# Four-block kernel on eight cores: the projections of both attentions as single fp32 products of unsplit weights, and the first pair's work in another order

## Chip, cores and metric

The program runs on the 8 cores of one Trainium2 chip, one batch element of 512 tokens to a core, with nothing exchanged between them. The metric is the device time of the slowest core in microseconds (us), the median of several runs.

## What is computed

```python
x = x + attn_a(layernorm(x))   # 16 heads of 64, rotary + Fourier encoding on q and k, softmax over 512 keys
x = x + ffn(layernorm(x))      # binarised weights, 128 -> 512 -> 128, gelu
x = x + attn_b(layernorm(x))   # 16 heads of 8, chunks of 128 tokens, plus attention to chunk means
x = x + ffn(layernorm(x))
# in attn_a:
qkv = x @ w_qkv.T
q = q * cos + rotate_half(q) * sin + (fourier @ w_fproj.T + b_fproj)     # k likewise
out = softmax(q k^T / 8) v ; return out @ w_out.T + b_out
```

x is 8 x 512 x 128 in fp32; the weights are the same on every core.

## The kernel before

Each engine has its own program, written out by hand with semaphores. Tokens lie on partitions in four tiles of 128.

**First attention** (`first_attention`): the 16 heads go in 8 pairs, a pair to a step. A step has four units, one to 128 queries. For a unit, PE forms scores in one orientation (`score`, L672), DVE takes their negated maxima (`maxima`, L1027), PE adds these (`shift`, L641) to the scores that it forms again in the turned orientation from split operands (`all_products`, three fp16 products, L658), ACT takes the exponentials in PSUM (`exps`, L835) and their fp16 high part (`probs_hi`, L843), DVE the low part (`probs_lo`, L1035), and PE multiplies by the values (`values`, L698 to L700). The turned scores have two buffers. DVE divides (`normalise`, L1042, L1044), PE turns the heads (`turn_out`, L713), and from step 4 on multiplies by the output weights of the first four pairs (`project_out`, L723).

Step g also prepares the pairs to come. PE projects query and key of pair g+2 and the values of pair g+1. An fp32 product is replaced by three fp16 ones (`three_products`, L73 to L75): x and each weight are a high and a low half. `act_weights` (L265) and `dve_weights` (L271) split the weights of a pair, `act_later` and `dve_later` (L313, L318, L333) those of the second attention. The rotation of pair g+2: DVE multiplies by cos (`times_cos`, L1010), ACT copies the projection to SBUF (`copy_full`, L851), SP moves it by four DMAs into the rows of its rotation partners (`move_partners`, L947), POOL multiplies by sin, adds the Fourier term and sums (`rotate`, L538, L550, L553), ACT takes the high half (`rotated_hi`, L859) and POOL the low half (`rotated_lo`, L561; `value_lo`, L960). Pairs 0 and 1 don't use the DMAs: PE projects their partner rows too, 32 output rows at a time (`project_partners`, L580), and DVE multiplies by sin (L1018). Steps begin on DVE with `times_cos` of the query of pair g+2, on ACT with `rotated_hi` of pair g+1.

The cos, sin and Fourier tables stand twice, once with 1/8 in them for the query. Before step 0 PE issues 12 matmuls that nothing reads (`fill`, L81), and 7 in step 0.

**Second attention** (`after_first_attention`): layer norm by halves, projections by groups of four heads in four copies (`project_items`), `mask_items` on ACT (L1556) and `split_items` on DVE (L1716), and 16 units of scores, maxima, exponentials and values. The projections of the second half lie in its units 0 to 4, the products with the chunk means in units 0 and 5. The feed-forward blocks lie between and behind.

Of the kernel before, what the change touches and what calls it, by code (L numbers as in the profile page):

```python
# [14 lines left out]
P = 128  # L15
# [68 lines left out]
class Norm:  # L84


    def __init__(self, s, x_all, ident, minus_half, turn_to, groups):
# [6 lines left out]
        self.xt_hi = s.sb("xt_hi", [P, BANK], F16)  # L94
        self.xt_lo = s.sb("xt_lo", [P, BANK], F16)
# [63 lines left out]
class Prepare:  # L159


    def __init__(self, nc, ctx, raw, d, x_all, ident, minus_half, wa, wf, wb, turn_bank, four_bank):
# [13 lines left out]
        self.lo_once = s.sb("lo_once", [P, 2, DIM], F16)  # L176
        self.raw_b = {k: s.sb(f"w{k}_b_raw", [P, DIM], F32) for k in "kqv"}
# [7 lines left out]
        self.tables_in = s.sem("tables_in")  # L185
        self.w_first_in = s.sem("w_first_in")
        self.w_second_in = s.sem("w_second_in")
        self.w_rest_in = s.sem("w_rest_in")
        self.later_in = s.sem("later_in")
        self.half_set = s.sem("half_set")  # L190
        self.w_hi_ready = s.sem("w_hi_ready")
        self.w_split = s.sem("w_split")
        self.four_mm = s.sem("four_mm")
        self.four_k_ready = s.sem("four_k_ready")
        self.four_q_ready = s.sem("four_q_ready")
        self.bias_added = s.sem("bias_added")
        self.other_hi_ready = s.sem("other_hi_ready")
        self.alpha_reduced = s.sem("alpha_reduced")
        self.lo_once_ready = s.sem("lo_once_ready")
        self.signs_ready = s.sem("signs_ready")  # L200
        self.lo_spread = s.sem("lo_spread")
        self.bias_scaled = s.sem("bias_scaled")

        self.to_split = []
        for k, t in self.raw_b.items():
            hi, lo = wb[f"{k}_hi"][:], wb[f"{k}_lo"][:]
            if k == "v":
                self.to_split.append((t[:], hi, lo, WSCALE))
            else:
                stacked = lambda x: x.rearrange("p (n c) -> p n c", c=COPIES)  # L210
                self.to_split.append((t[:].unsqueeze(2).to_broadcast([P, DIM, COPIES]), stacked(hi), stacked(lo), BSCALE))
        self.LATER = 16 * (10 + len(self.raw_b))
        self.act_pieces = {1: 0, 2: 1, 3: 2, 4: 3, 5: 4, 6: 5}
        self.dve_pieces = {1: 0, 4: 2, 5: 3, 6: 4}

    def sp_loads(self, sp):
# [4 lines left out]
        for to, name in ((self.fourier, "fourier"), (self.w_four, "w_four"), (self.b_four, "b_four")):  # L221
# [34 lines left out]
    def weights(self, n):  # L256
# [159 lines left out]
def first_attention(nc, ctx, raw, d, x_all, ident, minus_half, banks, wa, wf, wb, f1, between):  # L416
# [147 lines left out]
    def pe_program(pe):  # L564
# [245 lines left out]
        for g in (at(0), at(1)):  # L810
# [8 lines left out]
            if g.at(0):  # L819
                project_v(g)  # L820
# [1167 lines left out]
```

## Time and profile before

| | us |
|---|---|
| median of 3 runs (lowest to highest) | 191.61 (191.12 to 192.42) |
| the profiled execution's own time | 190.8 |
| its span, on its slowest core | 189.0 |
| spans of the eight cores | 186.3 to 189.0 |
| begin of DVE's steps 1 to 5 (its first L1010) | 38.31, 51.36, 64.37, 77.48, 90.18 |
| end of the first attention's steps | about 120 |
| begin of the second attention's units | 147.5 |

The own time is 1.8 us over the span, for what lies around it. PE is busy for 87% of the span, DVE 81%, ACT 72%, POOL 53%; the stages have different limits, so a share over the span doesn't name the bound of one.

### The profile page before, as it was taken

The page shows a single profiled execution, that of the slowest core. Times are in us where ns is not written, and L with a number is a line of the kernel's source. Part 1 is how long each engine was busy: PE and PEld are TensorE (multiplying, and loading weights), DVE is VectorE, ACT ScalarE, POOL GpSimd, SP SyncE. Part 2 cuts the span into 40 slices and gives each one's busy share as a digit, 9 for nine tenths or more (in the row PEclk, how much of TensorE's full clock was granted, in tenths as well). Part 3 has the DMA queues.
Part 4 walks back from the last instruction along what each step waited for, and adds up shares of the span by engine and source line. Part 5 has one row for each costly group of instructions (what it writes and reads, how often), then busy time and mean ns, then how long its engine had stood idle before and what let it go on. Part 6 is the DMA issues. An engine that isn't in the chain of part 4 may idle for free.

```text
span 189.0 us, 6487 instructions; the slowest of 8 cores (186.3 to 189.0 us)
## 1 busy us (share of the span) xinstructions
PE 164.4 (87%) x2671; PEld 117.6 (62%) x2671; DVE 153.3 (81%) x279; ACT 136.8 (72%) x222; POOL 100.4 (53%) x110
## 2 busy tenths in 40 slices
PE   2996899889889799798997989999996899997774
PEld 2731246567467476586776778788685566564464
DVE  3559997999997999999999998865668897787432
ACT  3222539979999999899899995865479377554583
POOL 0208998989968969969899716002311040202320
PEclk9999799999999999999999999999999999999999
DMA  4899304012022031030120000000000000000001
GB/s 105 235 302 312 70 0 99 17 45 73 3 52 66 0 76 42 13 89 17 45 73 2 5 3 3 0 3 0 3 0 0 3 0 0 5 3 0 5 0 56
DMA packets 6605, 8.64 MB, mean 46 GB/s; under 512 B 2032, under 2 KB 3728, under 8 KB 6448
## 3 DMA queue, kind: packets, MB, share of 16 engines
q1 hardware_dynamic: 6432, 7.97, 15.6%
q8 instruction: 21, 0.34, 0.7%
q10 hardware_dynamic: 144, 0.26, 0.5%
q14 instruction: 8, 0.07, 0.1%
HBM read 4.82 MB, written 0.26 MB: 27 GB/s over the span
## 4 chain that ended last, share of the span: by engine, by line
DVE 31%; PE 27%; ACT 18%; issue 15%; DMA 4%; SPq 2%; POOL 1%; DVEq 0%; ACTq 0%
DVE ah_neg_max L1027 8%; ACT m_banks L835 6%; DVE ah_pt_lo L1035 6%; DMA aw_sin<-in_sin 4%; DVE ah_cos_part L1010 4%; PE m_banks L1170 3%; ACT ah_pt_hi L843 3%; DVE aw_w_lo L271 3%; ACT ah_qk_full L851 2%; PE m_banks L1415 2%; PE m_banks L81 2%; PE m_banks L1440 2%; PE m_banks L1426 2%; DVE b_neg_max L1766 1%; PE m_banks L658 1%
## 5 line engine op out<-in xcount | busy, mean ns | idle before, releaser
L1035 DVE TENSOR_TENSOR ah_pt_lo<-m_banks,ah_pt_hi 128x1024 f16<-128x1024 f32 x32 | 39.0, 1219 | 4.5 <-ACT ah_pt_hi L843 4.5
L1027 DVE TENSOR_REDUCE ah_neg_max<-m_banks 128x2 bf16<-128x1024 f32 x32 | 38.9, 1214 | 0.7 <-PE m_banks L672 0.5
L835 ACT ACTIVATE m_banks<-m_banks 128x1024 f32<-128x1024 f32 x32 | 32.7, 1021 | 3.3 <-PE m_banks L641 3.3
L843 ACT ACTIVATE ah_pt_hi<-m_banks 128x1024 f16<-128x1024 f32 x32 | 32.8, 1025 | 0.9
L698 PE MATMUL m_banks<-ah_v_hi,ah_pt_hi 128*128 128x65 f16 x256 | 26.6, 195 | 0.7
L698 PEld LDWEIGHTS m_banks<-ah_v_hi,ah_pt_hi 128*128 128x128 f16 x256 | 23.1, 97 | 5.8 <-issue 4.0
L699 PE MATMUL m_banks<-ah_v_lo,ah_pt_hi 128*128 128x64 f16 x256 | 26.5, 192 | 0.0
L700 PE MATMUL m_banks<-ah_v_hi,ah_pt_lo 128*128 128x65 f16 x256 | 26.4, 193 | 0.0
L550 POOL TENSOR_TENSOR ah_sin_part<-ah_sin_part,aw_four 128x512 f32<-128x512 f32 x15 | 19.2, 1278 | 8.4 <-DVE ah_sin_part L1018 7.5
L699 PEld LDWEIGHTS m_banks<-ah_v_lo,ah_pt_hi 128*128 128x128 f16 x256 | 23.4, 98 | 0.1
L700 PEld LDWEIGHTS m_banks<-ah_v_hi,ah_pt_lo 128*128 128x128 f16 x256 | 23.4, 97 | 0.0
L561 POOL TENSOR_TENSOR ah_rot_lo<-ah_cos_part,ah_rot_hi 128x512 f16<-128x512 f32 x16 | 18.9, 1183 | 5.1 <-ACT ah_rot_hi L859 5.1
L553 POOL TENSOR_TENSOR ah_cos_part<-ah_cos_part,ah_sin_part 128x512 f32<-128x512 f32 x15 | 19.7, 1314 | 1.2
L641 PE MATMUL m_banks<-t_unit,ah_neg_max 64*128 64x256 bf16 x128 | 18.0, 277 | 2.1 <-DVE ah_pt_lo L1035 1.9
L538 POOL TENSOR_TENSOR ah_sin_part<-ah_sin_part,aw_sin 128x512 f32<-128x512 f32 x12 | 16.0, 1331 | 3.6 <-DMA ah_sin_part<-ah_qk_full 3.6
L1579 ACT ACTIVATE b_probs_t<-m_banks 128x512 f32<-128x512 f32 x16 | 9.5, 596 | 9.1 <-PE m_banks L1426 9.1
L672 PE MATMUL m_banks<-ah_rot_hi 64*128 64x512 f16 x64 | 12.4, 385 | 2.5 <-ACT ah_rot_hi L859 1.4
L859 ACT ACTIVATE ah_rot_hi<-ah_cos_part 128x512 f16<-128x512 f32 x16 | 10.0, 627 | 6.0 <-POOL ah_cos_part L553 5.3
L641 PEld LDWEIGHTS m_banks<-t_unit,ah_neg_max 64*128 64x128 bf16 x128 | 6.3, 93 | 12.9 <-issue 7.6
L658 PE MATMUL m_banks<-ah_rot_lo,ah_rot_hi 64*128 64x128 f16 x256 | 12.5, 216 | 0.0
L658 PE MATMUL m_banks<-ah_rot_hi,ah_rot_lo 64*128 64x128 f16 x256 | 12.5, 216 | 0.0
L658 PE MATMUL m_banks<-ah_rot_hi 64*128 64x128 f16 x256 | 12.5, 216 | 0.0
(220 smaller groups left out, 432.6 us busy)
## 6 DMA issues: line engine op xcount, KB each, us to landing
ah_sin_part<-ah_qk_full SPq DMA_DIRECT2D x48, 64.0 KB, 2.1
p_w_raw<-in_w_a SPq DMA_DIRECT2D x1, 1152.0 KB, 10.0
aw_cos<-in_cos SPq DMA_DIRECT2D x2, 256.0 KB, 5.0
aw_sin<-in_sin SPq DMA_DIRECT2D x2, 256.0 KB, 6.5
aw_wo<-in_wo_a SPq DMA_DIRECT2D x1, 512.0 KB, 9.3
p_w_raw<-in_w_a SPq DMA_DIRECT2D x2, 192.0 KB, 6.4
m_x_all<-in_x ACTq DMA_DIRECT2D x1, 256.0 KB, 3.4
p_w_raw<-in_w SPq DMA_DIRECT2D x1, 256.0 KB, 9.4
```

Of the source, the lines that this page charges most:

```text
L550: eng.tensor_tensor(sin_of, sin_of, four[:, which, :], ALU.add).then_inc(sin_steps[which], 1)
L553: eng.tensor_tensor(cos_of, cos_of, sin_of, ALU.add).then_inc(rotated[which], 1)
L561: eng.tensor_tensor(rot_lo[:, g.par(), which, :], cos_part[:, g.par(), which, :], rot_hi[:, g.par(), which, :], ALU.subtract).then_inc(rot ...
L641: done = pe.matmul(turned[:, u % 2, h, :, rows], neg_max[rows, u, h:h + 1].to_broadcast([half, P]), unit[rows, rows].unsqueeze(1).to_broad ...
L658: done = pe.matmul(turned[:, u % 2, h, j, :], of_k[rows, par, 1, j * P:(j + 1) * P], of_q[rows, par, 0, q], start=False, stop=False, skip_ ...
L698: pe.matmul(to[:, 0:HEADCOLS], p_hi, v_hi[:, par, j, h, :], start=(j == 0), stop=False)
L699: pe.matmul(to[:, 0:A_HEAD], p_hi, v_lo[:, par, j, h, :], start=False, stop=False)
L700: done = pe.matmul(to[:, 0:HEADCOLS], p_lo, v_hi[:, par, j, h, :], start=False, stop=(j == TILES - 1))
L835: act.activation(turned[:, u % 2, :, :, :], turned[:, u % 2, :, :, :], ACT.Exp).then_inc(exp_ready, 1)
L843: act.activation(pt_hi[:, u, :, :, :], turned[:, u % 2, :, :, :], ACT.Copy).then_inc(pt_hi_ready, 1)
L1027: dve.tensor_reduce(neg_max[:, u, :], scores[:], AX.X, ALU.max, negate=True).then_inc(max_ready, 1)
L1035: dve.tensor_tensor(pt_lo[:, u, :, :, :], turned[:, u % 2, :, :, :], pt_hi[:, u, :, :, :], ALU.subtract).then_inc(pt_split, 1)
```

## The change

The splitting of the weights of both attentions goes, with its buffers; PE takes the fp32 weights as loaded and one fp32 copy of the transposed x, scaled on ACT (`act_full`). The feed-forward blocks keep their halves. Each table stands once: 1/8 moves into the exponential's scale, the Fourier bias becomes a 33rd row of the product. Loads are reordered. DVE takes the low half of pair 0's values, ACT the signs ahead of step 0, POOL adds the output bias in step 3. Step 0 has an order of its own, and the fills of step 0 and before it go.

```diff
@@ Norm
+    def act_full(self, act, n):
+        act.wait_ge(self.turned, n + 1)
+        act.activation(self.xt_full[:, self.tokens(n)], self.turn_to(n), ACT.Copy,
+                       scale=self.full_scale).then_inc(self.xt_ready, 1)
@@ Prepare.sp_loads
-        for half in range(2):
-            sp.dma_start(wa["cos"][:, half, :], d["cos"][half]).then_inc(self.tables_in, 16)
-            sp.dma_start(wa["sin"][:, half, :], d["sin"][half]).then_inc(self.tables_in, 16)
+        sp.dma_start(wa["cos"][:], d["cos"]).then_inc(self.cos_in, 16)
+        sp.dma_start(wa["sin"][:], d["sin"]).then_inc(self.sin_in, 16)
         sp.dma_start(self.w_raw[:, 1, :], d["w_a"][:, 1, :]).then_inc(self.w_second_in, 16)
+        sp.dma_start(self.w1t_raw[:], d["w1t"]).then_inc(self.w2t_in, 16)
+        sp.dma_start(self.w2t_raw[:], d["w2t"]).then_inc(self.w2t_in, 16)
+        sp.dma_start(self.w_raw[:, 2:4, :], d["w_a"][:, 2:4, :]).then_inc(self.w_third_in, 16)
+        sp.dma_start(self.w_raw[:, 4:A_PAIRS, :], d["w_a"][:, 4:A_PAIRS, :]).then_inc(self.w_rest_in, 16)
@@ add_rotation
+        added = four_bank if n == 0 and which == 1 else four[:]
-        eng.tensor_tensor(sin_of, sin_of, four[:, which, :], ALU.add).then_inc(sin_steps[which], 1)
+        eng.tensor_tensor(sin_of, added, sin_of, ALU.add).then_inc(sin_steps[which], 1)
@@ project, project_partners, project_v
-            three_products(pe, projected(g, kind), w_hi[:, a, kind, :], w_lo[:, a, kind, :], xt_hi[:],
-                           xt_lo[:]).then_inc(ready, 1)
+            pe.matmul(projected(g, kind), w_raw[:, a, kind * P:(kind + 1) * P], xt_full[:], start=True,
+                      stop=True).then_inc(ready, 1)
...
+            for own, other in partner_rows:
+                of_w = w_raw[:, a, slice(kind * P + other.start, kind * P + other.stop, 2)]
+                done = pe.matmul(to[own:own + quarter, :], of_w, xt_full[:], start=True, stop=True,
+                                 skip_group_check=True)
...
-                done = three_products(pe, projected(g, V)[:, t * P:(t + 1) * P], xt_hi[:, x], xt_lo[:, x],
-                                      w_hi[:, a, V, :], w_lo[:, a, V, :])
+                done = pe.matmul(projected(g, V)[:, x], xt_full[:, x], w_raw[:, a, V * P:(V + 1) * P], start=True,
+                                 stop=True)
@@ PE, step 0
+        def first_step():
+            g, nxt, later = at(0), at(1), at(2)
+            unscored(g, 0)
+            score(g, 2)
+            by_heads(g, 1)
+            query(later)
+            unscored(g, 2)
+            values(g, 0)
+            key(later)
+            score(nxt, 0)
+            project_v(nxt)
+            by_heads(g, 3)
+            values(g, 1)
@@ ACT and DVE, every step
-            if g.number + 4 < A_PAIRS:
-                prep.act_weights(act, g.number + 4)
-            if g.number in prep.act_pieces:
-                prep.act_later(act, prep.act_pieces[g.number])
+            if g.at(6):
+                prep.act_biases(act)
...
-            if g.number + 4 < A_PAIRS:
-                prep.dve_weights(dve, g.number + 4)
-            if g.number in prep.dve_pieces:
-                prep.dve_later(dve, prep.dve_pieces[g.number])
-            if g.at(3):
+            if g.at(6):
+                prep.dve_alpha(dve)
                 between.dve_widen(dve)
@@ second attention, project_items (project_v and project_means likewise)
-                mm = three_products(pe, items(h, g)[:, which, :], w[f"{name}_hi"][:, cols], w[f"{name}_lo"][:, cols],
-                                    xt_hi[:, half_tokens(h)], xt_lo[:, half_tokens(h)])
+                mm = pe.matmul(items(h, g)[:, which, :], group_columns(name, g), xt_full[:, half_tokens(h)], start=True,
+                               stop=True)
```

On DVE, between the constants and the first low part of pair 0's probabilities, the kernel before has this order (pn_xt_lo is x's low half, aw_w_lo a pair's low weights, ah_neg_max the maxima, ah_pt_lo the low part):

```order
L1010 TENSOR_TENSOR ah_cos_part<-m_banks,aw_cos 128x512
L1018 TENSOR_TENSOR ah_sin_part<-m_banks,aw_sin 128x512
L1027 TENSOR_REDUCE ah_neg_max<-m_banks 128x2
L1010 TENSOR_TENSOR ah_cos_part<-m_banks,aw_cos 128x512
L1018 TENSOR_TENSOR ah_sin_part<-m_banks,aw_sin 128x512
L271 SCALAR_TENSOR_TENSOR aw_w_lo<-p_w_raw,aw_w_hi 128x384
L1027 TENSOR_REDUCE ah_neg_max<-m_banks 128x2
L271 SCALAR_TENSOR_TENSOR aw_w_lo<-p_w_raw,aw_w_hi 128x384
L1010 TENSOR_TENSOR ah_cos_part<-m_banks,aw_cos 128x512
L1027 TENSOR_REDUCE ah_neg_max<-m_banks 128x2
L1010 TENSOR_TENSOR ah_cos_part<-m_banks,aw_cos 128x512
L1035 TENSOR_TENSOR ah_pt_lo<-m_banks,ah_pt_hi 128x1024
```

There it now reads:

```order
L1031 SCALAR_TENSOR_TENSOR ah_v_lo<-m_banks,ah_v_hi 128x512
L1011 TENSOR_TENSOR ah_cos_part<-m_banks,aw_cos 128x512
L1042 TENSOR_REDUCE ah_neg_max<-m_banks 128x2
L1025 TENSOR_TENSOR ah_sin_part<-m_banks,aw_sin 128x512
L1042 TENSOR_REDUCE ah_neg_max<-m_banks 128x2
L1011 TENSOR_TENSOR ah_cos_part<-m_banks,aw_cos 128x512
L1025 TENSOR_TENSOR ah_sin_part<-m_banks,aw_sin 128x512
L1042 TENSOR_REDUCE ah_neg_max<-m_banks 128x2
L1050 TENSOR_TENSOR ah_pt_lo<-m_banks,ah_pt_hi 128x1024
L1011 TENSOR_TENSOR ah_cos_part<-m_banks,aw_cos 128x512
```

The two low-weight rows are gone, the second maxima stand ahead of pair 1's key, and pair 0's first low part ahead of pair 2's query.

On ACT, around the first exponentials of pair 0 (L835, L843; ah_rot_hi is pair 1's high part, ah_qk_full the copy of a projection of pair 2), before:

```order
L859 ACTIVATE ah_rot_hi<-ah_cos_part 128x512
L851 ACTIVATE ah_qk_full<-m_banks 128x512
L835 ACTIVATE m_banks<-m_banks 128x1024
L843 ACTIVATE ah_pt_hi<-m_banks 128x1024
L859 ACTIVATE ah_rot_hi<-ah_cos_part 128x512
L851 ACTIVATE ah_qk_full<-m_banks 128x512
```

And now:

```order
L813 ACTIVATE m_banks<-m_banks 128x1024
L822 ACTIVATE ah_pt_hi<-m_banks 128x1024
L813 ACTIVATE m_banks<-m_banks 128x1024
L822 ACTIVATE ah_pt_hi<-m_banks 128x1024
L838 ACTIVATE ah_rot_hi<-ah_cos_part 128x512
L838 ACTIVATE ah_rot_hi<-ah_cos_part 128x512
L830 ACTIVATE ah_qk_full<-m_banks 128x512
L813 ACTIVATE m_banks<-m_banks 128x1024
L822 ACTIVATE ah_pt_hi<-m_banks 128x1024
L830 ACTIVATE ah_qk_full<-m_banks 128x512
```

The copy of pair 2's query, from which its partner moves start, stood ahead of every exponential and now stands behind two units of them.

## Rows read from the trace of the kernel before

**Rows 1.** The page: busy us of each engine, share of the span, instructions.
```profile
PE 164.4 (87%) x2671; PEld 117.6 (62%) x2671; DVE 153.3 (81%) x279; ACT 136.8 (72%) x222; POOL 100.4 (53%) x110
```

**Rows 2.** Busy time by windows: steps 1, 2, 4, 5, 6 on DVE.
```profile
core 6: us, PE busy (x) PEld busy (x) DVE busy (x) ACT busy (x) POOL busy (x), PEclk, DMA share, GB/s
38.31:51.36 13.05, 11.64 (x240) 8.35 (x238) 12.98 (x18) 12.15 (x18) 11.84 (x10) 1.00 0.17 43
51.36:64.37 13.01, 11.62 (x240) 8.34 (x238) 11.91 (x16) 12.37 (x20) 10.45 (x10) 1.00 0.18 43
77.48:90.18 12.70, 11.47 (x232) 8.73 (x232) 12.63 (x16) 11.93 (x18) 10.97 (x10) 1.00 0.18 45
90.18:103.04 12.86, 11.70 (x261) 9.24 (x257) 12.71 (x16) 12.12 (x19) 11.65 (x11) 1.00 0.18 43
103.04:114.47 11.43, 10.85 (x231) 8.91 (x226) 10.61 (x15) 11.14 (x16) 6.58 (x8) 1.00 0.02 4
```

**Rows 3.** Timeline, step 2: DVE's low weights and one wait; ACT's added pieces.
```profile
59.97 0.55 DVE L271 SCALAR_TENSOR_TENSOR aw_w_lo<-p_w_raw,aw_w_hi 128x384 f16<-128x384 f32 x1
61.55 1.23 DVE L1035 TENSOR_TENSOR ah_pt_lo<-m_banks,ah_pt_hi 128x1024 f16<-128x1024 f32 x1 [1.03 <-ACT ah_pt_hi L843]
58.04 0.53 ACT L265 ACTIVATE aw_w_hi<-p_w_raw 128x384 f16<-128x384 f32 x1
59.44 1.02 ACT L835 ACTIVATE m_banks<-m_banks 128x1024 f32<-128x1024 f32 x1
```

**Rows 4.** Group by line: busy us and mean ns of the weight splitting on DVE.
```profile
L271 DVE SCALAR_TENSOR_TENSOR aw_w_lo<-p_w_raw,aw_w_hi 128x384 f16<-128x384 f32 x8 | 7.5, 937 | 1.1 <-ACT aw_w_hi L265 1.1
```

**Rows 5.** PE by line and timeline: fp16 and fp32 products, column strips, weight loads.
```profile
10.05 0.38 PE L73 MATMUL m_banks<-pn_xt_hi,aw_w_hi 128*128 128x512 f16 x1
10.27 0.38 PE L74 MATMUL m_banks<-pn_xt_lo,aw_w_hi 128*128 128x512 f16 x1
8.79 1.12 PE L277 MATMUL m_banks<-p_fourier,p_w_four 32*128 32x512 f32 x2 [0.24 <-DMA p_b_four<-in_b_four]
182.33 2.00 PE L1170 MATMUL m_banks<-m_w,f_hidden 128*128 128x128 f32 x16
152.68 0.43 PE L1440 MATMUL m_banks<-b_probs_t,t_v_cols 128*32 128x128 f32 x8
L1170 PEld LDWEIGHTS m_banks<-m_w,f_hidden 128*128 128x128 f32 x64 | 7.7, 191 | 0.6 <-ACT f_hidden L1161 0.6
```

**Rows 6.** Timeline from the start to step 1, in order of engines.
```profile
8.59 0.60 ACT L150 ACTIVATE pn_xt_hi<-m_banks 128x512 f16<-128x512 f32 x1 [2.04 <-PE m_banks L144]
12.65 0.69 DVE L1010 TENSOR_TENSOR ah_cos_part<-m_banks,aw_cos 128x512 f32<-128x512 f32 x1 [1.55 <-DMA aw_sin<-in_sin]
15.74 1.69 DVE L550 TENSOR_TENSOR ah_sin_part<-ah_sin_part,aw_four 128x512 f32<-128x512 f32 x1
19.46 1.23 DVE L1027 TENSOR_REDUCE ah_neg_max<-m_banks 128x2 bf16<-128x1024 f32 x1
25.40 0.28 PE L641 MATMUL m_banks<-t_unit,ah_neg_max 64*128 64x256 bf16 x2
26.59 0.60 ACT L851 ACTIVATE ah_qk_full<-m_banks 128x512 f32<-128x512 f32 x1 [3.07 <-DVE ah_cos_part L1010]
31.20 1.27 POOL L538 TENSOR_TENSOR ah_sin_part<-ah_sin_part,aw_sin 128x512 f32<-128x512 f32 x1 [0.30 <-DMA ah_sin_part<-ah_qk_full]
37.39 0.62 ACT L859 ACTIVATE ah_rot_hi<-ah_cos_part 128x512 f16<-128x512 f32 x1
22.00:24.00 2.00, 2.00 (x6) 0.74 (x5) 2.00 (x2) 0.63 (x1) 2.00 (x2) 0.50 0.01 2
```

**Rows 7.** Windows: the second attention's first-half projections, and its units 0 to 4.
```profile
141.00:145.50 4.50, 2.95 (x27) 2.47 (x26) 3.59 (x14) 4.49 (x11) 0.69 (x1) 1.00 0.00 0
149.30:157.50 8.20, 8.20 (x141) 5.92 (x138) 6.32 (x17) 6.16 (x13) 2.24 (x7) 1.00 0.01 2
```

More of the change, by code:

```diff
@@ L416, in first_attention @@
 def first_attention(nc, ctx, raw, d, x_all, ident, minus_half, banks, wa, wf, wb, f1, between):
-    w_hi, w_lo, wo, cos, sin, four = (wa[k] for k in ("w_hi", "w_lo", "wo", "cos", "sin", "four"))
+    wo, cos, sin, four = (wa[k] for k in ("wo", "cos", "sin", "four"))
     STEPS = A_PAIRS
@@ L576, in project_partners @@
             quarter = A_HEAD // 2
-            products = ((w_hi, xt_hi), (w_hi, xt_lo), (w_lo, xt_hi))
-            for i, (of_w, of_x) in enumerate(products):
-                for own, other in partner_rows:
-                    done = pe.matmul(to[own:own + quarter, :], of_w[:, a, kind, other], of_x[:],
-                                     start=(i == 0), stop=(i == len(products) - 1), skip_group_check=True)
+            for own, other in partner_rows:
+                of_w = w_raw[:, a, slice(kind * P + other.start, kind * P + other.stop, 2)]
+                done = pe.matmul(to[own:own + quarter, :], of_w, xt_full[:], start=True, stop=True,
+                                 skip_group_check=True)
             done.then_inc(ready, 1)
@@ L919, in act_program @@
         prep.act_loads(act)
-        prep.act_weights(act, 0)
-        prep.norm.act_hi(act, 0)
+        prep.norm.act_full(act, 0)
         prep.act_four(act)
-        prep.act_weights(act, 1)
+        act.wait_ge(consts_set, 2)
+        first_value_hi()
         rotated_hi(at(0), 0)
-        act.wait_ge(consts_set, 2)
         rotated_hi(at(0), 1)
-        prep.act_weights(act, 2)
-        value_full(at(0))
-        value_hi(at(0))
-        prep.act_weights(act, 3)
-        run(act, step)
+        prep.act_signs(act)
+        first_step()
+        for n in range(1, STEPS):
+            step(at(n))
         for half in range(2):
@@ L988, in pool_program @@
             rotated_lo(pool, at(0), which)
-        add_rotation(pool, 0, at(1))
-        value_lo(at(0))
-        add_rotation(pool, 1, at(1))
-        prep.pool_bias(pool)
+        for which in range(2):
+            add_rotation(pool, which, at(1))
         run(pool, step)
@@ L1047, in normalise, with first_step @@
                 ALU.mult).then_inc(heads_ready, 1)
+        def first_step():
+            g, nxt, later = at(0), at(1), at(2)
+            maxima(g, 2)
+            probs_lo(g, 0)
+            times_cos(later, 0, "q")
+            maxima(g, 3)
+            times_cos(later, 1, "k")
+            probs_lo(g, 1)
+            maxima(nxt, 0)
+            probs_lo(g, 2)
+            maxima(nxt, 1)
+            normalise(g, 0)
         def step(g):
@@ L1092, in dve_program @@
         dve.tensor_copy(unit[:], ident[:]).then_inc(consts_set, 1)
-        prep.norm.dve_lo(dve, 0)
-        prep.dve_four(dve)
         times_both(at(0), 0, "q")
-        prep.dve_weights(dve, 1)
         times_both(at(0), 1, "k")
         add_rotation(dve, 1, at(0))
-        times_both(at(1), 0, "q")
+        first_value_lo()
+        times_cos(at(1), 0, "q")
         maxima(at(0), 0)
+        times_sin(at(1), 0)
+        maxima(at(0), 1)
         times_both(at(1), 1, "k")
-        prep.dve_weights(dve, 2)
-        maxima(at(0), 1)
-        prep.dve_weights(dve, 3)
-        run(dve, step)
+        first_step()
+        for n in range(1, STEPS):
+            step(at(n))
         probs_lo(at(STEPS - 1), 3)
```

318 lines of the change are left out of this document (150 added, 168 removed).

## Prediction
> **What bounds the kernel now.** I read the page first: PE 87%, DVE 81%, ACT 72%, POOL 53% of the span [rows 1]. That names no bound, so the windows by step come next [rows 2]. In step 1 DVE is busy for 12.98 of 13.05 us, in step 4 for 12.63 of 12.70, in step 5 for 12.71 of 12.86: DVE sets these. In step 2 it is busy for only 11.91 of 13.01; its timeline shows one wait of 1.03 us for ACT's high part, and ahead of that ACT has extra pieces from 58.04 to 59.44, 1.40 us of them [rows 3]. So a step is as long as the sum of the engine with the most to do, and the weight splitting decides which. Without its low weights (59.97, 0.55 us) and the wait, DVE's step 2 is 13.01 - 1.03 - 0.55 = 11.43 us [rows 3]; ACT's, without 1.40 and some 0.2 of waits, 11.4. POOL is busy for 10.45 to 11.84 of a step and PE for 11.5 to 11.7 [rows 2]. Four engines stand within half a us of each other once the splitting is gone.
>
> The timeline of the start comes third [rows 6]. DVE's first product with cos waits until 12.65 for the fourth table. The first maxima come at 19.46, but PE's first shift at 25.40: between them lie two low-weight operations on DVE, and PE's fills. DVE enters step 1 at 38.31.
>
> **Prices.** A 512-column projection is three fp16 matmuls, starting 0.22 us apart (10.05, 10.27): 0.65 us. The fp32 product of the Fourier term is recorded as two matmuls over 1.12 us, about 0.2 of them the way through the array as behind every matmul here, so some 0.86 for the next to start [rows 5]. That is +0.21 for each query and key. Of 128 columns, sixteen fp32 matmuls took 2.00 us, 0.115 from start to start; pair values were twelve fp16 at 0.055 = 0.67 and become eight such, 0.92: +0.25. A pair costs PE 0.67 us more.
>
> On DVE eight low-weight operations go, mean 0.94 us [rows 4]; alone one takes 0.55 [rows 3]. Of DVE's own operations the Fourier sum with both operands in SBUF took 1.69 us beside POOL's work, against 0.69 for a product from PSUM [rows 6]. The new one reads the Fourier term from PSUM, so I take 0.7. The Trainium skill says why (SBUF — State Buffer, "Who interferes with whom"): a DVE instruction with two SBUF inputs contends with a GpSimd instruction that reads SBUF, one with a single SBUF input doesn't. By that rule too the new sum costs 0.7; without it, it would cost 1.7 and DVE would start the first maxima 1 us later.
>
> **A. Start and step 0: -3.0 us.**
> - The copy of the transposed x took 0.60 from 8.59 [rows 6]; with no low weights ahead of the normalisation it ends near 8.9. PE's projection starts near 9.2 and is done at 10.2. Only the cos table must have landed, the fifth load and not the ninth: with 5 us to landing it is in by 8. DVE's first product moves from 12.65 to 10.3.
> - PE then does query, partners, key, partners, values, pair 1's query and partners: seven pieces of 0.86 and 0.1 between, to 16.0. I count a partner product at one fp32 price, its four 32-row strips side by side. The trace shows strips in fp32 side by side in the second attention: eight matmuls in 0.43 us [rows 5], where 0.115 each would be 0.9. The first maxima come at 16.5 instead of 19.46.
> - Maxima (1.2), pair 1's sin product (0.6), then PE's shift at 19.0 instead of 25.40. So 6.4 us are gained there: 2.9 from before, 3 from DVE's two low weights, and the fills.
> - Most of it is then lost. ACT does two units of exponentials (about 20.1 to 22.2 and, behind the fourth maxima, which now wait for pair 1's key on DVE, 23.3 to 25.3) and two high parts before it copies pair 2's query at 26.3. Before, that copy began at 26.59 [rows 6]. SP's four moves and POOL hang on it: POOL began 4.0 us after the copy's end, at 31.20, and three operations of 1.3 us later the pair is rotated, at 35.2 then and 35.0 now. ACT opens step 1 with that pair's high part, at 37.39 before; it had slack of 2.2 us and now has none.
> - DVE alone would enter step 1 at 33.8; behind POOL, ACT enters it at 35.1, and the key, 4 us behind the query, may hold it to 36. I take 35.3 for 38.31. Ends: 33.8 (-4.5) and 37.4 (-0.9).
>
> **B. Steps 1 to 3: -3.2.** They took 13.05, 13.01 and 13.11. Floors now: DVE 11.43, ACT 11.4, POOL up to 11.8, PE at most 11.62 + 0.67 = 12.3 (its busy time holds tails that later work can cover). I take 12.0 each, 36.0 for 39.2. POOL's output bias (1.3 us) moves to step 3; POOL's operations lie behind the pair's rotation there and have steps 4 and 5, longer on PE, to catch up. Ends: 11.5 and 12.5, so -4.7 and -1.7.
>
> **C. Steps 4 and 5: -0.5.** PE has the output product as well: 11.47 + 0.67 = 12.1 and 11.70 + 0.67 = 12.4, and waits. DVE falls to 11.5. I take 12.5 each for 12.70 and 12.86. Ends: 12.2 and 13.0, so -1.2 and +0.4.
>
> **D. Steps 6 and 7: 0.** Step 6 has only the values' product (+0.25) and on DVE now the row sums and the wide bias (some 1.2 us), where it idled for 0.8 [rows 2]; ACT loses 0.7 of splitting. Ends: -0.4 and +0.4.
>
> **E. Second attention: +0.9.** In its first half's projections ACT is busy for 4.49 of 4.50 us and PE for 2.95 [rows 7]: the 0.11 more for each of eight products is hidden behind the masks, which start after ACT's table load anyway. From 149.3 to 157.5 PE is busy for 8.20 of 8.20 us. There each of four groups takes two 256-column products, +0.21 a group, the values +0.13, the means -0.1 for ten instructions in place of fifteen: +0.9, all on the path. DVE's missing low halves were off the path. Ends: +0.4 (if PE's tails cover some) and +1.3.
>
> **Sum.** -3.0 - 3.2 - 0.5 + 0 + 0.9 = -5.8. The profiled execution took 190.8, so 185.0; the median of the runs is 191.6, so 185.8.
>
> **A rule against it.** The one fp32 weight load group of full width that I quote has a mean of 191 ns [rows 5], and still its matmuls started every 115 ns: loads overlap with products. The Trainium skill (TensorE: Matmul & The Clock Gate, "Weight-path perf modes") says that the fast weight load isn't used for fp32. By that rule loads could stand bare under short products; it makes the third rival below, while by the rows the sum stays.
>
> **Rivals.**
> 1. The pair's rotation holds everything: the copy for pair 2 slips with PE at half clock in step 0, as it was at 22 to 24 us (0.50 in the column of the clock, six fills long [rows 6]), now without fills to raise it. Step 1 begins at 37.4 (-0.9), steps 1 to 3 run at 12.4 behind POOL (-2.0), 4 and 5 at 12.7 (-0.2), +0.9: -2.2, so 189.4. For it: POOL's 11.84. Against: POOL's operations get shorter when DVE's two-input ones go.
> 2. The whole lead is kept: -4.5, steps at 11.5 and 12.2 (-4.7, -1.2), +0.4: -10.0, so 181.7. For it: steps that ran exactly at one engine's sum. Against: PE's 12.3.
> 3. Weight loads stand bare: eight loads of 0.19 a pair make 1.5 for the values where I count 0.92, +0.6 in each of seven steps, +0.4 in the second attention, +4.6: 190.4. Against it: 115 ns.
> 4. Slower: the four strips of a partner product, which for 512 fp32 columns with weights two apart no row shows, run one after another. Then each of four groups takes 3.4 instead of 0.86 us, +2.6 each, all ahead of the second maxima: +10.3, so 196.1. It turns the sign from 2.3 us a group on. Against it: eight strips in 0.43 us [rows 5].
>
> **Chances.** Forecast 0.56; rival 1 0.15; rival 2 0.13; rival 3 0.09; rival 4 0.07. The likeliest has 183.8 to 187.8 of its own; with rivals 1 to 3 the range is 181.6 to 190.4. About 1% (1.9 us) is what a measurement can tell from no change, so faster means under 189.7: forecast, rival 2 and most of rival 1, 0.81. Within 1%: the rest of rival 1 and rival 3, 0.12. Slower: 0.07.
>
> **What would show it.** First cos product on DVE near 10.3; first shift near 19; copy of pair 2's query near 26 with POOL's sin product 4 us behind; DVE's step begins 12.0 apart in steps 1 to 3 and 12.5 after, with PE and no longer DVE or ACT next to full; fp32 projections of 0.86, partner products of the same length; PE full and longer by 0.9 in the second attention's first units. I am wrong in A if step 1 begins before 34 or after 37, in B if a step takes under 11.5 or over 12.5, and in the prices if a partner product takes over 1.2 us.

## The result, and the profile after

The changed kernel took 214.69 us (median of 4 runs, 213.94 to 214.94) against 191.37 us before (4 runs on the same chip): ratio 1.1217, 95% interval 1.1142 to 1.1292. It is slower by 23 us, where 185.8 us was forecast, and outside the range. The profiled execution took 214.81 us. The page, for the engines' busy time, TensorE's granted clock in 40 slices and the chain that ended last:

```profile
PE 200.6 (94%) x2558; PEld 143.5 (67%) x2558; DVE 142.7 (67%) x263; ACT 133.9 (63%) x208; POOL 97.1 (46%) x109
PEclk9998888888888888888888888888876865555559
PE 90%; DVE 3%; issue 2%; ACT 2%; DMA 2%; POOL 0%; DVEq 0%; ACTq 0%
```

PE has 113 instructions fewer than in [rows 1] and is busy for 36 us more. DVE gave back 10.6 us of work, as the change intended, and hardly stands on the chain any more (3%, where it had 31%). The row of the clock says why: 9s before, but for one 7, and now 8s from the fourth slice on and 5s at the end. The cores of that execution:

```profile
core 0: 212.8 us, clock 0.776
core 1: 203.4 us, clock 0.837
core 2: 207.3 us, clock 0.809
...
core 6: 201.2 us, clock 0.847
```

Before, all eight had 0.991 to 1.000 and 186.3 to 189.0 us. The windows of steps 1, 2, 4 and 5, of 10 us in the second attention, and of the stretch behind it (busy time by engine, then the clock), with the instructions just ahead of the last:

```profile
36.66:50.03 13.37, 13.37 (x234) 9.65 (x233) 11.60 (x14) 11.67 (x16) 12.98 (x12) 0.81 0.17 42
50.03:63.41 13.38, 13.38 (x234) 9.66 (x234) 11.70 (x16) 11.78 (x17) 12.47 (x11) 0.81 0.17 43
76.80:91.34 14.54, 14.54 (x242) 10.80 (x241) 11.83 (x15) 12.64 (x18) 13.47 (x12) 0.81 0.16 39
91.34:104.70 13.36, 13.36 (x240) 10.48 (x240) 11.22 (x12) 11.09 (x15) 9.94 (x10) 0.81 0.16 41
155.00:165.00 10.00, 9.56 (x78) 6.66 (x79) 5.53 (x15) 4.13 (x8) 2.24 (x7) 0.71 0.00 0
172.00:200.00 28.00, 26.66 (x241) 16.27 (x240) 13.00 (x41) 9.54 (x19) 3.69 (x10) 0.50 0.01 1
```
```profile
170.68 1.23 PE L1392 MATMUL m_banks<-b_x_mean,m_k 128*128 128x2 f32 x8
171.77 0.41 PE L1393 MATMUL m_banks<-b_x_mean,m_v 128*128 128x2 f32 x2
```

Against [rows 2] DVE, ACT and POOL have the work that was forecast (DVE 11.6 to 11.8 for 13.0), and PE is full in every step. So there are two losses of clock. One is a level of 0.81 from 14 to 16 us on, on all eight cores; the other three runs left no trace, but their mean clocks of 0.775 to 0.849 on every core say the same. The other is 0.50, the lower of TensorE's two own levels (1.2 GHz), from about 172 us to 206 us on this core; it falls right behind the ten fp32 products of the means at 170.68 to 172.18. These products come twice, and behind the first time, at 157.1 to 158.5 us, this core had some 3 us of 0.50 as well: they are in the 0.71 of 155 to 165 us. The two account for the difference between cores: 7 of 32 core spans escaped the long 0.50 and lie at 200.6 to 203.4, the others at 206.8 to 212.9.

The start, at full clock up to 14 us (PE, then DVE, ACT and POOL):

```profile
9.04 1.12 PE L260 MATMUL m_banks<-p_fourier,p_w_four 33*128 33x512 f32 x2
10.09 1.12 PE L529 MATMUL m_banks<-pn_xt_full,p_w_raw 128*128 128x512 f32 x2
11.15 1.06 PE L538 MATMUL m_banks<-pn_xt_full,p_w_raw 128*32 128x512 f32 x8
12.14 1.12 PE L529 MATMUL m_banks<-pn_xt_full,p_w_raw 128*128 128x512 f32 x2
18.07 1.34 PE L529 MATMUL m_banks<-pn_xt_full,p_w_raw 128*128 128x512 f32 x2
11.26 0.69 DVE L1011 TENSOR_TENSOR ah_cos_part<-m_banks,aw_cos 128x512 f32<-128x512 f32 x1 [3.29 <-PE m_banks L529]
28.23 0.59 ACT L830 ACTIVATE ah_qk_full<-m_banks 128x512 f32<-128x512 f32 x1
32.84 1.27 POOL L497 TENSOR_TENSOR ah_sin_part<-ah_sin_part,aw_sin 128x512 f32<-128x512 f32 x1 [2.68 <-DMA ah_sin_part<-ah_qk_full]
```

A 512-column fp32 product starts the next after 1.06 us, its four 32-row strips after 0.99 (1.12 and 1.06 long in the record). At 18.07 the same product is 1.34 long: 1.12 / 0.81 = 1.38.

The 0.81 level comes to some cores and not to others, from run to run. It always took both cores of a neighbouring pair (0 and 1, 2 and 3, and so on), so I count pairs. The kernel before had it in 3 of the 172 pairs of its 43 runs in this study; its medians hold either way.

### The profile page after: what moved, and what is told of

It is laid out like the page before. It is cut to its first block, busy times and chain, and to the rows that moved or that the text cites. A ratio compares the mean times of both kernels' runs of the same rounds, so it can differ in the third digit from the quotient of the medians.

```text
span 212.8 us, 6231 instructions; the slowest of 8 cores (201.2 to 212.8 us)
## 1 busy us (share of the span) xinstructions
PE 200.6 (94%) x2558; PEld 143.5 (67%) x2558; DVE 142.7 (67%) x263; ACT 133.9 (63%) x208; POOL 97.1 (46%) x109
## 4 chain that ended last, share of the span: by engine, by line
PE 90%; DVE 3%; issue 2%; ACT 2%; DMA 2%; POOL 0%; DVEq 0%; ACTq 0%
PE m_banks L618 11%; PE m_banks L529 9%; PE m_banks L601 6%; PE m_banks L660 5%; PE m_banks L81 5%; PE m_banks L1366 5%; PE m_banks L578 5%; PE m_banks L662 4%; PE m_banks L1194 4%; PE m_banks L632 4%; PE m_banks L661 4%; PE m_banks L1465 4%; PE m_banks L1440 3%; PE m_banks L1451 3%; PE m_banks L685 2%; PE m_banks L704 2%
## 5 line engine op out<-in xcount | busy, mean ns | idle before, releaser
L813 ACT ACTIVATE m_banks<-m_banks 128x1024 f32<-128x1024 f32 x32 | 32.4, 1013 | 13.9 <-PE m_banks L601 13.4
L660 PE MATMUL m_banks<-ah_v_hi,ah_pt_hi 128*128 128x65 f16 x256 | 29.4, 204 | 0.0
L661 PE MATMUL m_banks<-ah_v_lo,ah_pt_hi 128*128 128x64 f16 x256 | 29.2, 201 | 0.0
L662 PE MATMUL m_banks<-ah_v_hi,ah_pt_lo 128*128 128x65 f16 x256 | 29.2, 202 | 0.0
L660 PEld LDWEIGHTS m_banks<-ah_v_hi,ah_pt_hi 128*128 128x128 f16 x256 | 25.4, 102 | 4.3 <-issue 3.8
L661 PEld LDWEIGHTS m_banks<-ah_v_lo,ah_pt_hi 128*128 128x128 f16 x256 | 26.0, 104 | 0.1
L662 PEld LDWEIGHTS m_banks<-ah_v_hi,ah_pt_lo 128*128 128x128 f16 x256 | 26.0, 103 | 0.0
L509 POOL TENSOR_TENSOR ah_sin_part<-aw_four,ah_sin_part 128x512 f32<-128x512 f32 x15 | 19.0, 1268 | 9.2 <-DVE ah_sin_part L1025 8.2
L529 PE MATMUL m_banks<-pn_xt_full,p_w_raw 128*128 128x512 f32 x32 | 20.6, 732 | 0.1
L1011 DVE TENSOR_TENSOR ah_cos_part<-m_banks,aw_cos 128x512 f32<-128x512 f32 x16 | 11.0, 690 | 10.0 <-PE m_banks L529 10.0
L1788 DVE TENSOR_REDUCE b_neg_max<-m_banks 128x4 bf16<-128x512 f32 x16 | 10.8, 687 | 9.2 <-PE m_banks L1440 9.2
```

Source lines behind the costliest of these rows:

```text
L509: eng.tensor_tensor(sin_of, added, sin_of, ALU.add).then_inc(sin_steps[which], 1)
L529: pe.matmul(projected(g, kind), w_raw[:, a, kind * P:(kind + 1) * P], xt_full[:], start=True, stop=True).then_inc(ready, 1)
L660: pe.matmul(to[:, 0:HEADCOLS], p_hi, v_hi[:, par, j, h, :], start=(j == 0), stop=False)
L661: pe.matmul(to[:, 0:A_HEAD], p_hi, v_lo[:, par, j, h, :], start=False, stop=False)
L662: done = pe.matmul(to[:, 0:HEADCOLS], p_lo, v_hi[:, par, j, h, :], start=False, stop=(j == TILES - 1))
L813: act.activation(turned[:, u % 2, :, :, :], turned[:, u % 2, :, :, :], ACT.Exp, scale=A_SCALE).then_inc(exp_ready, 1)
```

## The experiments

The theory after the comparison was that the fp32 products pull the clock down; the rivals were the new order of the start, the missing fills, or the fills' new operands.

**e1, fp32 in the order of before.**
```diff
-            three_products(pe, projected(g, kind), w_hi[:, a, kind, :], w_lo[:, a, kind, :], xt_hi[:], xt_lo[:])
+            pe.matmul(projected(g, kind), w_raw[:, a, kind * P:(kind + 1) * P], xt_full[:], start=True, stop=True)
```
(partners and values alike.)

> The kernel before, with only the first attention's query, key, value and partner projections turned into single fp32 products of the raw weights (one more ScalarE copy makes the scaled fp32 x; the weights are still split and the high and low parts still feed the fills). Order, fills, loads and the second attention stay. Theory A (the fp32 products themselves pull the granted clock down): 0.81 on all cores from some 15 us on, through the first attention and what follows; TensorE full in steps 1 to 3 at 13.3 to 13.6 us each, time 196 to 206. Theory B (the new order, the missing fills or the new operands of the fills do it): clock 1.00, steps 13.0 to 13.2, time 191 to 194.

202.45 us (202.09 to 202.56, 3 runs). The cores of the profiled one:

```profile
core 2: 199.2 us, clock 0.849
core 3: 199.5 us, clock 0.849
core 4: 190.8 us, clock 0.991
core 5: 189.8 us, clock 1.000
```

6 of 12 pairs were at 0.81, from 15 us on in the run with a trace, where no core had 0.50 for long; the expectation had all cores. Order and fills were those of before, which beside it had 2 of 28 pairs, so fp32 alone brings the limit to half of the pairs. Cores 4 and 5 ran the same instructions at full clock and were 10 us faster.

**e2, the changed order with fp16 in the first attention.** The diff of e1 the other way round in the changed kernel, with `act_weights` and `dve_weights` back.

> The kernel after, with the first attention's projections as three fp16 products of split weights again (ScalarE makes the high parts, VectorE the low ones: pairs 0 and 1 at the start, 2 and 3 in step 0, 4 to 7 in steps 1 to 4). Order of the start, one table set, loads, fills and the fp32 second attention stay as in the changed kernel. Theory A: clock 1.00 through the whole first attention; the start keeps about 2 us of its gain, steps 1 to 3 take 12.5 to 13.1; time 187 to 191, unless the second attention's fp32 products pull the clock down there (then 190 to 196, 0.81 only from some 150 us on). Theory B: 0.81 from some 15 us on all cores, time over 203.

199.48 us (199.41 to 200.14, 5 runs). None of 20 pairs was at 0.81: the order and the missing fills are cleared of it. In the run with a trace the clock was 1.00 through the first attention, but for some 3.5 us at 0.50 between 22 and 36 us on five of the cores. But 13 of 40 cores had 0.50 for long (core 3 of the traced run from 158 us on, core 4 from 161 to 181 us), and these make the time: spans of 193.4 to 198.4, the rest 185.0 to 189.3 (later expectations quote 14 of 40; it is 13). The two clocks have separate causes.

**e3, fills of full numbers.**
```diff
+    between.fill_w, between.fill_x = rot_hi[:, 1, 0, 0:P], rot_hi[:, 1, 1, :]
...
-            keep_clock_up(pe, to, unit[:], wf["sign1"][:].bitcast(BF16), count)
+            keep_clock_up(pe, to, between.fill_w, between.fill_x, count)
```

> The kernel after, with the fills behind the first attention fed from rotated queries and keys (fp16, full of numbers) instead of a unit matrix and signs. Theory A2 (the half clock behind 158 us comes from fills whose operands are mostly zeros or constants): no 0.50 behind 150 us on any core, 0.81 stays to about 180 us, time 201 to 205. Theory B2 (the half clock comes from the gaps that a slower TensorE leaves, whatever the fills hold): 0.50 stays from some 172 us on most cores, time 212 to 216.

214.61 us (1 run). On the limited cores 0.50 stayed from 172 to 204 us, so the fills' operands aren't its cause. By luck this run shows the changed kernel at both clocks side by side:

```profile
core 1: 184.9 us, clock 1.000
core 2: 212.6 us, clock 0.776
core 3: 212.2 us, clock 0.775
core 4: 183.7 us, clock 1.000
```

Its steps 1 to 5 on core 1:

```profile
34.71:48.25 13.54, 12.52 (x256) 9.26 (x256) 11.66 (x16) 11.77 (x16) 13.15 (x12) 1.00 0.17 42
48.25:60.37 12.12, 11.76 (x239) 8.62 (x234) 11.61 (x16) 11.48 (x16) 11.81 (x10) 1.00 0.18 47
60.37:72.18 11.81, 11.76 (x238) 8.61 (x234) 11.45 (x16) 11.48 (x16) 11.15 (x10) 1.00 0.19 47
72.18:84.54 12.36, 12.19 (x226) 8.97 (x220) 11.63 (x15) 12.06 (x18) 12.05 (x10) 1.00 0.18 44
84.54:96.95 12.41, 12.30 (x262) 9.85 (x262) 11.61 (x14) 11.25 (x17) 11.65 (x12) 1.00 0.18 45
```

That is the kernel that the forecast described; the next section reads it.

**e4, fp32 only in pairs 0 and 1** (of the first attention; the second stays fp32).

> As the kernel after with fp16 projections in the first attention, but pairs 0 and 1 (the dense run of products at the start, 10 to 20 us) keep fp32. Theory A3 (the burst of the start trips the limit and the other dense work then holds it): 0.81 from some 15 us on and still 0.81 at 60 us, time 198 to 206. Theory A4 (the limit follows the share of fp32 in each stretch): 0.81 for at most some 15 us from 15 us on and 1.00 in steps 2 to 6, time 188 to 194. Theory B (not fp32): 0.81 throughout, over 203.

209.95 us (200.39 to 210.29, 3 runs): 0, 1 and 3 of four pairs of cores at 0.81. fp32 in pairs 0 and 1 alone can begin it. That it then holds through the fp16 steps is read from mean clocks alone (0.769 to 0.781 with spans of 207.7 to 208.4 on four cores, where the slowest cores of the changed kernel have 0.775 to 0.778), since the run with a trace is the one without it; there four cores had 0.50 instead.

**e5, every product fp16 in the new order.** As e2, and the second attention's weights split by ACT and DVE in steps 5 to 7.

> The changed kernel's order, one table set, loads and fills, with every projection of both attentions as three fp16 products again (VectorE makes the low halves: the first attention's in the start and steps 0 to 4, the second's in steps 5 to 7). Theory A (0.81 comes from fp32 in the first attention, 0.50 behind 155 us from fp32 in the second): clock 1.00 on all cores, spans 185 to 187.5, time 188 to 190.5. Rival C (the 0.50 comes from the second attention's fills with a unit matrix and signs): spans of 195 to 198 on one to four cores of each run, time 197 to 200, as in the run with fp32 in the second attention only. Rival B (the new order): the same.

187.11 us (186.79 to 187.38, 4 runs), ratio 0.9774, interval 0.9735 to 0.9813. No core left full clock for long, in either way; seven in the run with a trace had a short 0.50 before 60 us, as in e2. The fills kept their new operands, which settles them.

**e6, e2 with the fills of e3.**

> fp16 in the first attention, fp32 in the second, and the fills fed from rotated queries and keys. Theory A: 0.50 from 157 to 190 us stays on two or three of eight cores (14 of 40 core spans were over 192 without this edit), time 197 to 200. Rival C (the operands of the fills): no core span over 190, time 188 to 190.5.

193.46 and 199.18 us. 6 of 16 cores had it for long, by their mean clocks of 0.896 to 0.947; of the first run, core 7 was at 0.50 from 157 to about 177 us and its span of 191.7 made that run's time. So the operands don't matter at full clock either.

**e7, fp32 in the first attention, fp16 in the second.**

> The changed kernel with fp32 in the first attention and three fp16 products in the second. Theory A: 0.81 from some 15 us on most or all pairs of neighbouring cores up to some 175 us, no 0.50 behind 160 us; limited cores at 198 to 202, cores left at 1.00 at 184 to 186; time 200 to 204. So of the change's 22 us some 10 to 12 belong to each of the two clocks. Rival C: cores at 210 to 212 with 0.50 stay.

186.60, 199.09 and 199.65 us: 0, 1 and 3 pairs at 0.81, these cores at 196.2 to 197.8 and the others at 182.6 to 184.7. The limited cores' mean clock of 0.842 to 0.848 is that of e1's, whose trace has no 0.50. So 0.81 alone costs a core 14 us, and it takes two cores of eight to set the time of all. A core with both clocks took 212.6; in the changed kernel the cores that escaped the long 0.50 took 200.6 to 203.4, so the long 0.50 costs some 10 more, and the rest of the difference is what fp32 costs in the second attention at 0.81.

**e8, fp32 in pairs 2 to 7 alone.**

> fp32 only in the first attention's pairs 2 to 7 (steps 0 to 5), pairs 0 and 1 and the whole second attention in fp16. Theory A5 (the fp32 burst at 10 to 20 us starts the limit, the rest holds it): no core at 0.81, spans 184 to 187, time 187 to 190.5. Theory A6 (any fp32 product among dense fp16 work starts it, sooner or later): 0.81 sets in at 25 to 60 us on two to eight cores, those at 197 to 201.

185.96 and 186.56 us; no core limited. The fp32 products inside the steps, three quarters of e7's query, key and value products, started nothing.

**e9 and e10, which products of the start.** e9 has fp32 but for the partner products of pairs 0 and 1, e10 has fp32 in pairs 2 to 7 and in just those partner products.

> fp32 for the first attention's own query, key and value products of all eight pairs, three fp16 products for the partner products of pairs 0 and 1 alone, and for the second attention. Theory A7 (the limit starts with the partner products, whose four 32-row strips of 512 fp32 columns run side by side in an otherwise fp32 stretch): no core at 0.81, time 186 to 188.5. Theory A8 (any dense fp32 stretch in the start does it): 0.81 from some 15 us on two or more cores in at least one of four runs, those runs at 198 to 200.

> The reverse: pairs 0 and 1 have three fp16 products for query, key and values, and fp32 only in their partner products; pairs 2 to 7 fp32, second attention fp16. Theory A7: 0.81 on two or more cores in most runs, time 198 to 200. Theory A8: no core at 0.81 as the fp32 stretch is broken up, time 186 to 188.5.

e9: 200.85 us (198.08 to 203.66, 6 runs), 18 of 24 pairs at 0.81. e10: 186.43 us (185.96 to 198.22, 4 runs), 1 of 16. The partner products aren't the cause; the start's query, key and value products in fp32 are what matters most, whatever stands between them. The one pair in e10 went against the expectation of none. In e9 six cores had a mean clock under 0.83 and spans of 197.5 to 201.6; their runs left no trace, and what they lost beside the 0.81, with fp16 means, stays open.

**e11 and e12, what in the second attention brings 0.50.** Both have fp16 elsewhere. e11 has the ten products of the means in fp32:
```diff
-                three_products(pe, km[:, g, :], group_columns("k_hi", g), group_columns("k_lo", g), hi, lo)
+                pe.matmul(km[:, g, :], group_columns("k", g), mean, start=True, stop=True)
```
e12 the sixteen query and key items.

> Everything in fp16 products but the second attention's ten products of the means (2 columns each, fp32 weights, twice). Theory D (the 0.50 behind 155 us starts where these slow products with hardly any columns follow each other for 1.3 us): 0.50 from some 157 us on one to four of eight cores, spans of 193 to 198 there. Theory E (the fp32 items and values of 256 and 128 columns do it): no core span over 190, time 187 to 188.

> Everything in fp16 products but the second attention's sixteen query and key items of 256 columns. Theory E: 0.50 from 147 or 157 us on one to four of eight cores, spans of 189 to 198 there. Theory D: no core span over 190, time 187 to 189.5 (ScalarE has two more copies).

e11: 199.48 us (198.55 to 203.18, 4 runs), 14 of 32 cores over 192 us. e12: 189.02 and 189.58 us, none. The means do it. Their products in e11 on core 2, the second time they come, then two windows around them:

```profile
155.89 1.02 PE L1481 MATMUL m_banks<-b_x_mean,m_k 128*128 128x2 f32 x8
156.78 0.36 PE L1482 MATMUL m_banks<-b_x_mean,m_v 128*128 128x2 f32 x2
```
```profile
152.00:158.00 6.00, 5.61 (x88) 4.20 (x92) 4.91 (x15) 3.47 (x9) 0.35 (x1) 1.00 0.01 3
158.00:164.00 6.00, 6.00 (x67) 3.86 (x67) 3.01 (x8) 2.37 (x6) 0.93 (x6) 0.59 0.01 1
```

and in e5, core 1, the first and the last of fifteen fp16 ones:

```profile
154.42 0.16 PE L76 MATMUL m_banks<-b_xm_hi,m_k_hi 128*128 128x2 f16 x1
...
154.78 0.16 PE L78 MATMUL m_banks<-b_xm_hi,m_v_lo 128*128 128x2 f16 x1
```

From the first start to the last end, ten fp32 products of two columns hold PE for 1.25 us, fifteen fp16 ones for 0.5. PE counts as busy in both. Why the first costs the clock isn't shown beyond that: it is the stretch in which PE is longest at products of two columns.

**e13 and e15, the two good versions again; e14, a shorter operand.** e14 is e7 with
```diff
-        act.activation(self.xt_full[:, self.tokens(n)], self.turn_to(n), ACT.Copy,
-                       scale=self.full_scale).then_inc(self.xt_ready, 1)
+        act.activation(self.xt_short[:, self.tokens(n)], self.turn_to(n), ACT.Copy,
+                       scale=self.full_scale).then_inc(self.short_ready, 1)
+        act.wait_ge(self.short_ready, n + 1)
+        act.activation(self.xt_full[:, self.tokens(n)], self.xt_short[:, self.tokens(n)],
+                       ACT.Copy).then_inc(self.xt_ready, 1)
```
(`xt_short` is bf16, `xt_full` fp32.)

> The kernel of e8 again (fp32 in pairs 2 to 7, fp16 in pairs 0 and 1 and in the second attention), more often, since in e10 one run of four still had a pair of cores at 0.81. Theory A9 (each fp32 product raises the chance of the limit, the burst of the start most): 0 to 2 of some seven runs at 197 to 200, the others at 185.8 to 187. Theory A5 (only the burst starts it): none, all at 185.8 to 187.

> The kernel of e7 (fp32 in the first attention, fp16 in the second) with x rounded to bf16 before it is spread to the fp32 operand, by one more ScalarE copy at the start: the same fp32 products in number, shape and order, with 16 of the moving operand's bits zero. Theory F (the limit depends on the bits that the array works on): no core at 0.81 or far fewer than in e7 (8 of 24 core spans were at 196 or more) and e9 (31 of 48), time 187 to 188. Theory G (only the kind and number of products count): 0.81 on two or more cores in most runs, time 199 to 201.

> The kernel of e5 again, as the version that may beat both: every product fp16 in the new order. Theory A: no core at 0.81 or 0.50 for more than some 4 us, 186.8 to 187.4 in all runs; if a run of it reaches 195 or more, as one run in seven of the kernel before did, the limit also meets dense fp16 work.

e13: 185.87 us (185.61 to 186.80, 6 runs), ratio 0.9746 (0.9718 to 0.9773). e15: 187.24 us (187.05 to 187.87, 5 runs), ratio 0.9819 (0.9792 to 0.9847). e14: 186.37 us (186.17 to 186.81, 4 runs). No core was limited in any. (e9 had 36 of 48 core spans over 192, not the 31 quoted in the expectation.)

**e16 and e17, e7 and e14 side by side on another chip; e18, the changed kernel with fp16 means.**

> The kernel of e7 again, on the same chip as the short x beside it, since e7 and e14 ran on different occasions. Theories F and G both expect 0.81 on pairs of cores in most runs here (e7: two of three), those runs at 198 to 200. If no core is limited here, the comparison says nothing.

> The kernel of e14 again beside it. Theory F (bits of the operands): no run over 190. Theory G (kind and number of products; e14 was a chance of the occasion): as many limited runs as beside it, at 198 to 201.

> The changed kernel with only the second attention's means back as three fp16 products each (their weights are split by ScalarE and VectorE in steps 5 to 7, half a microsecond or so each). Theory D: no 0.50 behind 165 us for more than some 5 us on any core; cores at 0.81 end at 198 to 203, cores at 1.00 at 184 to 186; time 200 to 205 instead of 214. Theory H (with TensorE already at 0.81 the half clock comes from whatever products stand there): cores at 208 to 213 stay.

e16: 186.53 us (185.85 to 198.86, 5 runs), 1 of 20 pairs at 0.81. e17: 186.64 us (186.56 to 186.89, 4 runs), 0 of 16. e18: 186.97, 187.18 and 200.83 us; its one limited pair had spans of 199.1 and 198.6 at a mean clock of 0.845 and 0.850, so without the half clock that took such cores to 212. Theory D holds there too, on one pair. Two runs of three are faster than before, because neither clock was lost in them; putting the ten products back keeps the 0.50 away, and that the 0.81 came to 1 of 12 pairs here, and not to 16 of 16, is no work of theirs: e7's kernel had 1 of 20 beside it.

Pairs at 0.81, by kernel: fp32 in the start's own products 16 of 16 (the changed kernel), 2 of 4 (e3), 6 of 12 (e1), 4 of 12 (e4), 4 of 12 and 1 of 20 (e7, e16), 18 of 24 (e9), 1 of 12 (e18); fp32 behind the start 0 of 32 (e8, e13) and 1 of 16 (e10); fp16 in the first attention 0 of 88 (e2, e5, e6, e11, e12, e15); short x 0 of 32 (e14, e17).

## Why the prediction was wrong, point by point

**The step that failed is one that the prediction never wrote down:** every term took its duration from rows at clock 1.00 and assumed that the new products leave the clock there. Its "rule against it" weighed how fp32 weights are loaded, its rival 1 a few microseconds at half clock in step 0. The runs showed 0.81 in the place of 1.00 from 14 to 16 us on, and 0.50 from about 172 to 206 us. What fp32 does to the clock of the whole run was nobody's term, and it is some 26 of the 29 us between forecast and result (worked out under Sum below). The rows couldn't give it: before, 1.00 stands in [rows 2] and [rows 7] for fp16 work that keeps PE 87% busy.

The rule was in the Trainium skill, on the page whose other rule I used (TensorE: Matmul & The Clock Gate, "Part 1: The HAM clock gate"): a peak-current limit takes a whole die to 13/16 of the clock once three of its cores run dense matmuls, it depends on the data, and a program on all cores should be budgeted at that clock. The trace agrees on the level (13/16 is 0.8125, the rows have 0.81) and on its holding while the load lasts. It differs on the reach: e1 and e3 have pairs of neighbouring cores at 0.85 and 0.78 next to pairs of the same die at 1.00, and the kernel before, with PE 87% busy on all eight cores, had it in 3 of 172 pairs. There the measurement decides. By that rule, as an estimate, the first attention's steps come to 11.62 + 0.67 = 12.3 us of PE [rows 2] over 0.8125, 15.1 us; steps 1 to 3 took 13.4. Why less is argued only: PE's busy time holds the ends of products under which the next ones start.

The rest can be judged on e3's cores at full clock. Only core 1 is followed from term to term; against the core 6 of [rows 6] its terms are -3.6, -1.7, -0.8, -0.1 and +2.0.

- **Prices.** A 512-column fp32 product is 1.06 us to the next, not 0.86. I took 0.2 off the record for the tail, and it is 0.06. Partner products were forecast at the price of one, 0.99: right, so rival 4 is out. Bare weight loads (rival 3) don't show either: the four values' products took 0.99 for 0.92.
- **A, the start: -3.0.** Step 1 begins on DVE at 34.71 (core 1) and 33.54 (core 4) for 35.3: -3.6 and -4.8 against [rows 6]' core 6, but -1.8 and -3.0 against core 0 of before, which begins it at 36.52. On the mean of e3's four cores at full clock it is 34.2, and of before's eight 37.1: -2.9. Before's cores differ by when their first cos product comes, and the prediction read the latest: 12.65 behind a wait of 1.55 us for the sin table, where core 0 has it at 10.67 without one. So the 2.35 us that it booked for that product were there on core 6 and not on most cores. The 1.8 us by which core 6 lags stand at its first maxima already, 19.46 for core 0's 17.67, and haven't grown by step 1: its half clock at 22 to 24 us cost it nothing (nor did core 2's, 2.3 us late at the first maxima and 2.1 at step 1), and what rival 1 builds on that row falls with it. Core 0 of before:

```profile
17.67 1.23 DVE L1027 TENSOR_REDUCE ah_neg_max<-m_banks 128x2 bf16<-128x1024 f32 x1
36.52 0.68 DVE L1010 TENSOR_TENSOR ah_cos_part<-m_banks,aw_cos 128x512 f32<-128x512 f32 x1
```

  Inside A the cos product of core 1 came at 11.12 for 10.3, as I left PE's Fourier product (9.04 above) out of the queue ahead of the first projection. The first shift came at 19.83 for 19, the copy of pair 2's query at 27.19 for 26.3, and POOL at 31.75, 4.0 us behind the copy's end, as forecast. DVE's sum of the Fourier term from PSUM took 0.69 for 0.7.
- **B, steps 1 to 3: 12.0 each, -3.2.** 13.54, 12.12 and 11.81, -1.7. Step 1 is POOL's, 13.15 of 13.54 us busy with rotations that the earlier start pressed together; ACT waits for it twice for 0.8. That POOL's rotation holds the step is rival 1's mechanism, for one step and without a half clock ahead of it.
- **C, 12.5 each:** 12.36 and 12.41. **D, nothing:** -0.1 (25.6 us from the begin of step 6 to the first sum behind the first attention, for 25.7).
- **E, +0.9:** +2.0. From that first sum to the last sum of the kernel it took 58.0 us before, 58.0 in e7, 59.2 in e18 and 60.0 in e3, on cores at full clock. So items and values cost 1.2, which was forecast at 1.0, and the means +0.8, forecast at -0.1 by counting instructions. The same term that was mis-sized at full clock is the one that brings 0.50.
- **Sum.** -5.8 was forecast. e3's core 1 ends its last sum at 182.58, before's core 6 at 186.75: -4.2. The mean of e3's three cores that stayed at 1.00 (1, 4 and 5) is 182.0, that of before's eight 185.4: -3.4. For the whole kernel's time e16 without its limited run gives 186.4 with fp16 in the second attention, and with E's +2.0 that makes 188.4; e18's two runs at full clock, 187.0 and 187.2, make 187.9 with the means' +0.8. So 188 to 188.5 for the whole change, an estimate, as no run had the changed kernel at full clock on all cores. Without the clock the forecast of 185.8 would have been some 2.5 us off, on the hopeful side, with the time inside its range.

**What the change was worth, then.** Reordering and single tables with every product in fp16: about -4 us (e5 and e15: -4.3 and -3.7). fp32 inside the steps, on top: -0.9 to -1.4 (e8 against e5, e13 against e15). Part of that may be e5's short 0.50, since nearly all cores of e8 and e13 have a mean clock of 0.999 or 1.000; no run separates the two. fp32 in the start adds nothing and brings the 0.81. fp32 in the second attention costs 2.0 and brings the 0.50.

**What stays open.** How often the limit comes may differ between chips: the changed kernel had it in 16 of 16 pairs, e3 in 2 of 4, and no experiment separates the occasion from the fills there. The changed kernel itself ran on one occasion only, so its 23 us are shown for that one; elsewhere e18, which differs in the means alone, had 1 of 12 pairs. e1 and e2 show that fp32 in the first attention makes the 0.81 frequent, and e11, e12 and e5 that the fp32 means bring the long 0.50; what in the chip answers to them isn't shown. That e14 and e17 had 0 of 32 pairs and e7 and e16 5 of 32 speaks for the bits of the operands (e14 also has one more copy ahead of the first product), but with 3 limited runs in 8 against 0 in 8 it isn't settled. Why the start's products matter more than those in the steps is argued only: at 10 to 18 us all cores run them in step with nothing else between. e10 shows that fp32 behind the start isn't wholly safe; e5 is the version without any fp32 projection, and e13 the fastest.

## What to carry to other kernels

Where all cores run dense matmuls and the profile says 1.00, that clock is itself a term of the forecast: ask of every added or widened matmul format whether it can hold, and price the case in which it doesn't, by PE's busy share. Look at the clock row and the spans by core before any timeline; one run with some cores limited gives the price of the clock and the true effect of the change side by side. And don't turn products of a few columns into fp32 unmeasured: here ten of them, twice, cost 0.8 us at full clock and brought the long 0.50.

## What the hardware showed that was not expected

- A level of 0.81 in pairs of neighbouring cores, not in whole dies: in e1 cores 4 and 5 stayed at 1.00 while the other six had it from 15 us on. On e1's limited cores it went back to 1.00 at 175 to 176 us, some 25 us before their end.
- 0.50 while PE is recorded as busy for 6.00 of 6.00 us (e11, 158 to 164), behind those narrow products, and it held until about 188 us though the work behind it was that which ran at 1.00 in e5.
- 0.81 cost nothing in the step that another engine holds at full clock: step 1, POOL's, took 13.37 us at 0.81 and 13.54 at 1.00, while steps 2 to 4, PE's, were 1.3, 1.6 and 2.2 us longer.
